# SyncE's queue in an attention and expert kernel: shift rows ahead of the next batch's stack in the third and fourth unit

**Profiler page.** How to read it: one execution, slowest core, us unless ns; L and a number is a source line. 1 busy time by engine, 2 the same in 40 slices (tenths; PEclk the granted TensorE clock), 3 DMA queues, 4 the chain that set the end, 5 groups by cost and what they waited for, 6 DMA issues and landing times. The chain is left out here.

```text
span 778.1 us, 16196 instructions
## 1 busy us (share of the span) xinstructions
PE 688.4 (88%) x5614; PEld 437.2 (56%) x5614; DVE 549.5 (71%) x1486; ACT 446.9 (57%) x942; POOL 295.5 (38%) x391
## 2 busy tenths in 40 slices
PE   3899999799999999999999999999999885999920
PEld 2565545455545555554555555453388774999910
DVE  5788888688998888899888899882046631444436
ACT  3017677566676766667677676676554431555506
POOL 6011242113125732123672312374024645555555
PEclk8558999999999999899999999997699987999965
DMA  3415205403311540430343232014136665976144
GB/s 101 82 26 86 69 9 73 79 11 60 95 42 36 121 68 15 85 97 2 66 104 54 37 76 57 12 34 130 36 104 210 212 191 198 314 220 220 60 149 176
DMA packets 56208, 74.21 MB, mean 95 GB/s; under 512 B 8365, under 2 KB 38831, under 8 KB 56128
## 3 DMA queue, kind: packets, MB, share of 16 engines
q1 hardware_dynamic: 49760, 61.56, 31.5%
q0 software_dynamic: 4544, 8.47, 3.4%
q10 hardware_dynamic: 1824, 3.15, 1.2%
HBM read 41.78 MB, written 14.76 MB: 73 GB/s over the span
## 5 line engine op out<-in xcount | busy, mean ns | idle before, releaser
L747 ACT ACTIVATE pt<-ring_exp 128x512 f32<-128x512 f32 (+2 forms) x640 | 318.9, 558 | 205.2 <-PE ring_exp L1270 201.0
L852 DVE TENSOR_REDUCE neg<-ring_max 128x1 f32<-128x512 f32 (+3 forms) x640 | 370.0, 629 | 53.7 <-PE ring_max L1254 38.4
L1249 PE MATMUL ring_max<-k_st,q_st 62*128 62x512 f32 (+3 forms) x768 | 269.3, 435 | 14.5 <-DMA k_st<-qk 8.3
L1270 PE MATMUL ring_exp<-q_st,k_st 64*128 64x512 f32 (+3 forms) x768 | 246.3, 419 | 6.7 <-DMA q_st<-shift_t 3.7
L1249 PEld LDWEIGHTS ring_max<-k_st,q_st 62*128 62x128 f32 x768 | 134.8, 197 | 99.6 <-DVE neg L852 81.9
L1286 PE MATMUL o_bank<-pt,v_aug 128*32 128x512 f32 (+3 forms) x1536 | 170.7, 518 | 9.4 <-issue 8.9
L1270 PEld LDWEIGHTS ring_exp<-q_st,k_st 64*128 64x128 f32 x768 | 128.8, 193 | 73.1 <-ACT pt L747 44.3
L628 POOL TENSOR_SCALAR_AFFINE_SELECT pt<-pt 128x512 f32<-128x512 f32 x128 | 81.5, 637 | 194.5 <-ACT pt L747 190.7
L1254 PE MATMUL ring_max<-mask_r,mask_l 64*128 64x64 bf16 x1024 | 112.1, 203 | 0.0
L643 POOL DMA_INDIRECT rows_dram<-rows,row_i x64 | 62.5, 976 | 20.9 <-issue 20.4
L1254 PEld LDWEIGHTS ring_max<-mask_r,mask_l 64*128 64x128 bf16 x1024 | 56.7, 101 | 20.2 <-issue 7.2
(11 more groups left out here) (192 smaller groups left out, 670.1 us busy)
## 6 DMA issues: line engine op xcount, KB each, us to landing
w<-in_w_all SPq DMA_DIRECT2D x23, 578.0 KB, 4.5
rows<-x_dram SPq DMA_DIRECT2D x16, 256.0 KB, 4.2
q_st<-high SPq DMA_DIRECT2D x60, 64.0 KB
k_st<-high SPq DMA_DIRECT2D x60, 64.0 KB
q_st<-qk SPq DMA_DIRECT2D x60, 64.0 KB
k_st<-qk SPq DMA_DIRECT2D x60, 64.0 KB
xin<-rows_dram SPq DMA_DIRECT2D x23, 130.0 KB, 2.9
early_room<-in_w_all SPq DMA_DIRECT2D x8, 322.0 KB
```

The lines of the kernel that those rows point to most:

```text
L747: act.activation(pt[:, slot, head_slice(heads), 0:w], ring_exp[(FILL0[g] + k) % RING_EXP][:, 0:len(heads) * w] .rearrange("p (h w) -> p h ...
L852: dve.tensor_reduce(neg[:, q % 2, piece, head_slice(heads), i], ring_max[n % RING_MAX][:, 0:len(heads) * w].rearrange("p (h w) -> p h w", ...
L1249: last = pe.matmul(out, q_st[rows, q, h // 2, P * i:P * (i + 1)], k_st[rows, q, h // 2, k0:k0 + w], start=True, stop=not diag)
L1270: last = pe.matmul(ring_exp[s % RING_EXP][:, place * w:(place + 1) * w], k_st[rows, q, h // 2, P * j:P * (j + 1)], q_st[rows, q, h // 2, q ...
```

**Old kernel.**

- time, median of 3 (lowest to highest): 775.35 us (768.78 to 776.22)
- the profiled execution's own time: 779.9 us
- its span: 778.1 us
- TensorE matmul busy: 688.4 us (88%)
- VectorE busy: 549.5 us (71%)
- ScalarE busy: 446.9 us (57%)
- GpSimd busy: 295.5 us (38%)
- mean granted TensorE clock: 0.916
- SyncE's DMA queue: packets, MB, share of 16 engines: 49760, 61.56, 31.5%

**Task.**

```python
x = L0_attn_x                                   # (4, 1024, 128) float32, 16 heads of 8
q, k, v = split(x @ W_attn.T + b_attn)          # q and k times a rope factor
att = softmax(where(causal, q @ k.T / sqrt(8), -inf))
x = layernorm(x + (att @ v) @ W_proj.T + b_proj)
logits = x @ Wr + br                            # 8 experts, the best 2, softmax over the two
y = sum over the two: gate * (relu(x @ W1[e] + b1[e]) @ W2[e] + b2[e])
out = layernorm(x + y)
```

**Change tried.** In `unit` of SyncE's program, the stack of the next batch is issued after the shift rows in units q = 1, 2 and 3. Before, that held for q = 1 only, and in q = 2 and 3 the stack was issued first.

```diff
-            if q == 2:
-                if not (isinstance(b, int) and b == B - 1):
-                    stack(b + 1, 1)
-            if q == 3 and not (isinstance(b, int) and b == B - 1):
-                stack(b + 1, 2)
             if not absent(b, q, "mt+"):
                 shift_rows(b + (q + 1) // 4, (q + 1) % 4, side_at(b, q, "mt+"))
-            if q == 1 and not absent(b, q, "q0+"):
-
-                stack(b + 1, 0)
+            if q > 0 and not (isinstance(b, int) and b == B - 1):
+                stack(b + 1, q - 1)
```

**Outcome.** Faster: a run takes 0.66% less time than it did.

The kernel takes 770.35 us (median of 20 runs) instead of 773.61 us (20 runs of the kernel before, beside it). The ratio is 0.9934, with a 95% interval of 0.9905 to 0.9962: between 0.4% and 0.95% faster, about 5 us by the ratio and 3.3 us by the medians. The ratio leaves out the slowest executions, six of the change's 20 among them; over all 20 of each kernel the means are 770.66 and 773.73 us, a ratio of 0.996.

The account below looks back on a forecast made before the run. The prediction took TensorE to bound the attention units, idle only where a unit's first scores wait for data. Minus 5.5 us for the removed wait plus 1.5 us charged gave minus 4 us: 771 us, range 764 to 781 us.

Parts of the forecast that it names:

- the gain: End of the first batch's third unit: TensorE's wait for shift rows should go, about 5.5 us won, none in later batches.
- the charge: Shift rows of the next batch's first unit, issued later: 0 to 1 us lost in each of three batches, 1.5 us.
- The clock term: After TensorE's gap in the first batch's third unit: granted clock 0.77 for 7.5 us, worth about 1.7 us more.
- The lag: Two stacks back to back in the third unit: transfers end some 8 us behind their issue, about 4 us per stack.
- The store of x1: In the queue after the newly formed pair of stacks: moves from 191.50 to about 198 us, lands at about 208 us.
- The way to the other side: Shift rows also queue behind 512 KB of rows, 4 us late in three batches, clock lowered: 787 us; slower by over 1% 0.14.

**Why the prediction was right, and where its sum was off.**

The forecast was 771 us, 4 us less than the 775.35 us from which it counted; the kernel took 770.35 us beside 773.61 us. The main cause is the one named. At the end of the first batch's third unit TensorE stood for 3.74 us, because the shift rows, two small DMAs that release the next unit's first scores, landed 8.7 us after their issue. They had been issued behind two stacks (of 16 DMAs of 64 KB each). With the second stack behind them they land after 2.9 us, and the unit up to the next shift rows takes 29.81 us instead of 34.49 us. Moving the third unit's stack alone gives these 4.7 us whole (29.81 us; ratio 0.9927, 0.9866 to 0.9988), and moving it in the first batch alone does too (29.84 us). Moving the fourth unit's stack alone leaves the wait at 2.85 us and the ratio at 0.9982 (0.9937 to 1.0026).

That the sum itself came out so near is in part luck. In the profiles it is 3.6 us at the last batch's second unit where 4 us were forecast, but the gain was 0.8 us smaller than its term, the charge against it did not come, and a loss of 1.1 us that was not foreseen stood in its place.

Point by point:

- The gain was put at 5.5 us: the wait and 1.7 us for the lowered clock after it. It measured 4.7 us. The clock term was mis-sized: the gap and the clock together cost 4.68 us, so the 0.77 cost about 1.0 us and not 1.7. Part of the time, it seems, does not stretch with the clock. Nor does the price follow from the wait: with the fourth unit's stack alone moved, a wait of 2.85 us cost 0.8 us beyond itself, and with the shift rows on ScalarE's queue a wait of 2.50 us cost 3.9 us beyond itself (the unit took 36.21 us; the granted clock was 0.59 from 147.5 to 155 us, and 0.50 at 156 to 158 us).
- The lag was put at 4 us for each stack, 8 us for a pair. It was a little more: before the change the last packet of the pair ends at 145.02 us, 8.6 us after the last issue at 136.40 us, and after the change the stacks of the fourth and the next first unit go out back to back from 170.64 us, the last is issued at 192.71 us, and by the DMA packets of the trace they end at 202.33 us, 9.6 us later.
- The store of x1 (rows of the batch before, which the queue then loads back) was put at 198 us and its landing at 208 us, counting from the old times; less the 4.7 us, the trace has 193.48 us and the loads of rows that wait for it at 203.53 us. That step was right to within half a us.
- The charge of 1.5 us for three late shift rows, those of the next batch's first unit, was wrong: it was nothing. They were to be issued about 2.3 us later. SyncE issues them 1.0 us later in its unit in the second batch (35.84 us after the last ones, 34.80 us before), but TensorE did not wait, and the next ones make it up (31.34 us, 32.39 us before): 67.18 us for both units together, 67.19 us before. They landed 4.0 us after their issue, in time.
- The way to the other side, shift rows 4 us late in three batches, did not come. Behind the 512 KB of rows they landed after 4.0 us in the second batch, 1.1 us more than the usual 2.9 us, and after 2.9 us in the third and fourth.
- A loss that was not foreseen took the place of the charge. From 169.22 to 493.51 us the profile after loses 1.1 us again, 1.0 us of it in the second batch's third unit (31.55 us instead of 30.53 us), where the granted clock was 0.89 from 240 to 256 us instead of 1.00. That leaves 3.6 us at the last batch's second unit, beside 3.3 us by the medians.

That clock is not shown to belong to the change. It stood at 0.89 in three profiles of kernels in which the second batch's third unit has its stack behind the shift rows (the change, the third unit alone, half of the stack behind) and at 1.00 in four in which it has not; but the profile with the shift rows on ScalarE's queue, which has the old order there, lost 3.6 us in that same unit. A second such place, 300 to 322 us with 0.84, costs 2.4 us and is there before, after and with half of the stack behind, and absent with the third unit's stack alone, the fourth unit's alone, or the first batch's third unit's alone moved. The time from the shift rows of the first batch's third unit to those of the last batch's second unit adds up from these three pieces: 350.70 us with none of them (the third unit's stack moved in the first batch alone), 354.10 us after (1.0 and 2.4 more), 357.70 us before (4.7 and 2.4 more). Whether the narrower edits are faster than the change, as their medians of 767.03 and 768.54 us beside 770.35 us suggest, the intervals do not settle.

One thing of the mechanism was left loose, without harm to the sum. The prediction spoke of the shift rows as issued behind the stacks, which reads as if they stood in their queue. With the shift rows issued from ScalarE's empty queue they took 8.25 us all the same, and their first packet began only as the stacks' last ended. So the order within one queue is not what held them; something that both queues share was behind. The DMA engines are the likely place, since they were at work until then, but no run separates them from a stage ahead of them. The Trainium skill, "DMA: Bandwidth & Descriptors", says two things on this. Its section "Issuing engines are not separate DMA queues" says that DMAs from different engines share the same 16 DMA engines, so that a second issuer saves only issue time; the trace agrees, with 8.25 us from the other queue beside 8.7 us. Its section "Queues, rings and completion order" says that an engine takes the queues that have work in turn, packet by packet; by that the shift rows would have come in between, had they been queued at the engines. Here they did not for 5.3 us, so that rule did not help; whether it failed, or the rows had not reached the engines yet, is not shown.

What stays open is why the third unit's two stacks were behind only in the first batch. In the second batch the shift rows landed after 2.9 us with the same order, and the same 512 packets of two stacks took about 26 us there and 30.7 us in the first batch, from the first issue to the end of the last packet. The scatters (GpSimd's writes of rows for the experts) that run beside them from the second batch on are hardly the reason: with 13 of the 16 moved to the next unit there was still one wait, of 4.0 us, in the first batch.

**What to carry to other kernels.**

A short transfer that releases the busiest engine is best issued when the DMA engines have nothing left to work off: look in windows at whether their share and GB/s go on after the last issue, because the queue's own rows end with the issue and show a pause where the engines are 8 us behind. Here a second queue did not cure it; less in front did, and half a stack less was enough. Where profiles of one kernel differ by more than the change is worth, compare the times between the same two instructions in the stretch that repeats, and confirm with kernels that hold one part of the change each.

**What was not expected of the hardware.**

- Two transfers of 16 KB from an empty queue did not overtake 64 KB transfers that another queue had issued before them: 5.3 us from the issue to the first packet, where the stacks' last packet ended.
- Two stacks of 64 KB DMAs within SBUF, issued back to back in the first batch, ran at 65 to 71 GB/s with the DMA engines' share at 0.46 to 0.50, slower than the queue issued them (0.71 us each), so that the pair ended 8.6 us after its last issue (145.02 and 136.40 us in the kernel before). In the second batch the same pair was worked off faster (about 26 us for both instead of 30.7 us); why is open.
- From the shift rows of the last batch's second unit to the end it takes 281.0 us where the granted clock falls in the last unit (0.66 from 530 to 565 us), in the kernel before and in the one with half of the stack behind, and 270.7 to 271.3 us in five others. (The kernel with the scatters moved, which changes this stretch itself, took 281.5 us.) This, and not the change, makes most of the difference between the two profiles.
